# Beginning the layers' weight loads and the late loads on ScalarE's queue instead of SyncE's

## The chip, the core and the metric

The kernel runs on one core of one Trainium2 chip. The metric is the device time of one execution in microseconds (us), taken as the median of several runs. A core has five engines, each with an instruction list of its own that it works off in order: TensorE (PE in the profile), VectorE (DVE), ScalarE (ACT), GpSimd (POOL) and SyncE (SP). Any of them can wait for semaphores. Transfers (DMA) are begun by an instruction in one engine's list, here SP's or POOL's, go on that engine's queue, and are carried out by 16 transfer engines that all queues share.

## What is computed

The reference is a decoder of four layers with self-attention, cross-attention to a context of 77 rows and a gated feed-forward part, on two sequences of 512 rows and width 128, followed by four gated residual steps (the decoder itself, a quantised dense layer, a two-way cross-attention, and a mixture of four experts). Cut to what matters here:

```python
for l in range(4):
    h = rmsnorm(x, n1[l]); q, k, v = split(h @ Wqkv[l].T + bqkv[l])
    x = x + merge(softmax(rope(q) @ rope(k).T * s + causal) @ v) @ Wo[l].T + bo[l]
    h2 = rmsnorm(x, n2[l]); kc, vc = split(memory @ Wkv_c[l].T)
    x = x + merge(softmax((h2 @ Wq_c[l].T) @ kc.T * s + allowed) @ vc) @ Wo_c[l].T
    h3 = rmsnorm(x, n3[l])
    x = x + silu(h3 @ Wg[l].T) * (h3 @ Wu[l].T) @ Wd[l].T
x = rmsnorm(x, nf)
# ... then x0 + tanh(g0) * x, the dense layer, the two-way attention, the experts
```

There are 16 heads of width 8. All weights of a layer are fp32.

## The kernel before

Activations lie transposed, 128 features on the partitions and 512 rows along the free axis, one tile a sequence (b = 0, 1). The work is cut into pieces such as `("norm", b, 1)`, `("scores", b, g, v)` or `("w1", 1)`, and each piece has stages, one for each engine that works on it. `steps(b)` lists the pieces of a layer, `tail(b)` those behind the layers, each with the cost of every stage in us and the pieces that must be done before.

**The order is written out by a planner.** At build time `plan()` runs a list scheduler (`scheduled`) over these costs. Each engine takes, among the stages that could start within 0.2 us of the first (`PATIENCE`), the one with the earliest due time; the due times come from a plan of one sequence alone (`alone`), a period a layer, and tables of offsets (`SHIFT`, `SECOND`, `OF_LAYER`). For a piece whose last stage is on SP or POOL the planner adds a landing time (`LANDED`, else 2.3 us) before the followers may begin. The result sets three things: each engine's instruction list (`order`, `turns`), which of the eight PSUM banks a piece uses (`HOMES`), and how many filler matmuls TensorE gets ahead of a planned gap (`WARM`). On the chip only the order remains; semaphores do the rest.

**The pieces that the change touches.** W1 (query, key and value weights, 320 KB) with BV (64 KB), W2 (256 KB) and W3 (832 KB) each have one buffer. A layer's copy is loaded by SP when the last reader of the layer before is through: W1 when both `vals` pieces have been read by DVE (lines 884 to 888), W2 when `kvc` and both `oproj` have (889 to 892), W3 when both `down` have (893 to 896). `late` loads, once in layer 0, the weights for the part behind the layers: WX 512 KB, WP 1 MB, WV 2 MB, KW 32 KB (897 to 900). It waits for the mask steps, since WV's room holds the mask's working arrays before.

**What else is in SP's list**: the restacking of queries (`high`, `low`; line 776), constant or cross-attention rows (`fill`, 782), the row maxima `mt` that go into the stacked queries as extra rows (`mrow`, 879), and, after the last group of an attention, the regrouping of `oa` into `od` (the denominators, lines 805 and 883). POOL does the other half, `oa` into `on` (the numerators, line 1501), and the restacking of keys. ACT copies group results to `oa` (1366) and maxima to `mt` (1334), takes the exponentials (1362), the reciprocal of `od` by logarithm and exponential (`heads`, 1372 and 1374), the squares for a norm (1377) and the norm's root (1326, 1329). DVE takes the maxima (1683), and multiplies `on` by `od` (1690).

Of the kernel before, what the change touches and what calls it, by code (L numbers as in the profile page):

```python
# [28 lines left out]
B = 2  # L29
# [7 lines left out]
LAYERS = 4  # L37
# [55 lines left out]
    kclow=218.6, kvc=102.8, late=-11.3, low0=-73.0, low1=-24.1, low2=37.5, masks=368.9, mean=-5.3, moe=527.7,  # L93
# [29 lines left out]
    values1=(-33.7,15.8,23.4,0.0), w1=(12.9,-26.1,-23.2,0.0), w2=(20.6,-14.1,-21.8,27.7),  # L123
    w3=(-3.6,-3.7,4.6,-27.1))
AFTER_END = dict(pe=0.21, act=0.155, dve=0.135, sp=0.05, pool=0.05)
LANDED = dict(high=2.4, low=2.4, kchigh=2.4, kclow=2.4, mrow=2.3, fill=2.7, values=2.9, cvalues=2.9)
LANDING = 2.3
TABLE_LOAD = 1.28
TABLES = {name: "logexp" for name in ("norm", "scores", "cscores", "heads", "nf", "var", "s1", "s2")}
# [3 lines left out]
def steps(b):  # L133


    def unit(t, n):
        return n * (t + 2) * P / 2400 + 0.015, 2 * n * (t + 1) * P * 1.04e-3 + 0.065

    c = [(("norm", b, 1), [("pe", 0.87), ("act", 1.24), ("dve", 0.66)], [("down", b)])]
    for i in (1, 0):  # L140
        c += [(("rope", b, i), [("pe", 1.72), ("dve", 2.04)], [("norm", b, 1)]),
              (("high", b, i), [("dve", 1.06), ("pool" if i else "sp", 1.8)], [("rope", b, i)]),
              (("low", b, i), [("dve", 1.06), ("pool" if i else "sp", 1.8)], [("high", b, i, "dve")])]
    c += [(("vals", b), [("pe", 0.89), ("dve", 0.79)], [("norm", b, 1)])]
    for n, top, units, name, slots, values in ((1, "smax", S_UNITS, "scores", A_SLOTS, "values"),
                                               (2, "csmax", C_UNITS, "cscores", C_SLOTS, "cvalues")):
        if n == 2:
            c += [(("heads", b, 1), [("act", 1.18), ("dve", 0.61)], [("values", b, NG - 1)]),
                  (("oproj", b), [("pe", 0.87), ("dve", 0.74), ("act", 0.62)], [("heads", b, 1)]),
                  (("norm", b, 2), [("pe", 0.87), ("act", 1.24), ("dve", 0.66)], [("oproj", b)]),  # L150
                  (("qc", b), [("pe", 0.87), ("dve", 1.33)], [("norm", b, 2)]),
                  (("high", b, 2), [("sp", 1.8)], [("qc", b)]),
                  (("low", b, 2), [("dve", 1.06), ("sp", 1.8)], [("qc", b)])]
        before = [("masks", 0, 1)] + [("scores", b, g, v) for g in range(NG) for v in range(A_SLOTS)] if n == 2 else []
        c.append((("fill", b, n), [("sp", 0.75)], before))
        if n == 2 and b == 0:
            c += [(("masks", 0, k), [("dve", 3.0)], [("masks", 0, k - 1) if k else ("low", 0, 0, "dve")]) for k in range(2)]
        stacked = [("high", b, 0), ("low", b, 0), ("high", b, 1), ("low", b, 1)] if n == 1 else \
            [("high", b, 2), ("low", b, 2), ("kclow", 0), ("masks", 0, 1)]
        stacked.append(("fill", b, n))  # L160
        half = len(units) // PORTIONS
        for i, (t, _, k) in enumerate(units):
            pe, dve = unit(t, k) if n == 1 else (0.25, 0.71)
            c.append(((top, b, i), [("pe", pe), ("dve", dve)], stacked))
            if i % half == half - 1:
                c.append((("mrow", b, n, i // half), [("dve", 0.76), ("pe", 0.28), ("act", 0.48), ("sp", 0.75)],
                          [(top, b, k) for k in range(i - half + 1, i + 1)]))
        for g in range(NG):
            for v in range(slots):
                pe = (0.28 if v < 2 else 0.335) if n == 1 else 0.44  # L170
                c.append(((name, b, g, v), [("pe", pe), ("act", 0.91)], [("mrow", b, n, g // (NG // PORTIONS))]))
            last = [("sp", 0.75), ("pool", 0.0)] if g == NG - 1 else []
            c.append(((values, b, g), [("pe", 2.29 if n == 1 else 0.89), ("act", 0.5)] + last,
                      [(name, b, g, v) for v in range(slots)]
                      + [("vals", b) if n == 1 else ("kvc", 0)]
                      + ([(values, b, k) for k in range(g)] if last else [])))
    c += [(("heads", b, 2), [("act", 1.18), ("dve", 0.61)], [("cvalues", b, NG - 1)]),
          (("ocproj", b), [("pe", 0.87), ("dve", 0.7), ("act", 0.62)], [("heads", b, 2)]),
          (("norm", b, 3), [("pe", 0.87), ("act", 1.24), ("dve", 0.66)], [("ocproj", b)])]
    c += [(("ffn", b, i), [("pe", 1.72), ("act", 0.5), ("dve", 0.6)], [("norm", b, 3)]) for i in range(FC)]  # L180
    c += [(("down", b), [("pe", 3.44), ("dve", 0.7), ("act", 0.62)], [("ffn", b, i) for i in range(FC)])]
    if b == 0:
        c += [(("permute1", 0), [("pool", 0.85)], []), (("permute2", 0), [("pool", 0.45)], []),
              (("kvc", 0), [("pe", 0.8), ("act", 0.5)], [("permute2", 0), ("vals", 0)]),
              (("kchigh", 0), [("dve", 0.5), ("pool", 1.6)], [("kvc", 0)]),
              (("kclow", 0), [("dve", 0.5), ("pool", 1.6)], [("kchigh", 0, "dve")])]
    else:
        c += [(("w1", b), [("sp", 0.8)], [("vals", k) for k in range(B)]),
              (("w2", b), [("sp", 0.4)], [("kvc", 0)] + [("oproj", k) for k in range(B)]),
              (("w3", b), [("sp", 0.4)], [("down", k) for k in range(B)]), (("late", b), [("sp", 1.7)], [("smax", b, 0), ("masks", 0, 1)])]  # L190
    return c


# [35 lines left out]
           ("permute2", 0): [("w2", 1), ("kvc", 0)] + [("qc", b) for b in range(B)]}  # L229
EARLIER.update({("fill", b, 1): [("cscores", b, g, v) for g in range(NG) for v in range(C_SLOTS)] for b in range(B)})  # L230
ONCE = {"late", "masks"}


def kind(piece):
# [71 lines left out]
def scheduled(jobs, ahead, urgent, homes=None, patience=None):  # L306
# [36 lines left out]
    while waiting:  # L343
# [36 lines left out]
                banks[k] = seen  # L380
        if stage[j] == len(jobs[j]):
            waiting.remove(j)
            if engine in ("sp", "pool") and not name.startswith("permute"):
                seen += LANDED.get(name, LANDING)
            passed(j, None, seen)
    return begun
# [157 lines left out]
def build(nc, d, out):  # L544
    with ExitStack() as ctx:
# [276 lines left out]
        def _(sp):  # L822
# [38 lines left out]
            def do(piece, l):  # L861
# [12 lines left out]
                elif s == "low" and at[0] != 1:  # L874
                    restack_parts(sp, b, at[0], l, (1, 2))
                elif s == "mrow":
                    n, p = at
                    sp.wait_ge(W.free(piece, l), W.read(piece, l))
                    sp.dma_start(QST[b][MROW:P:MSTEP, p * PP2:(p + 1) * PP2, :], MT[b][:, p, :])\
                      .then_inc(m_landed[p][b], 16)  # L880
                elif s in ("values", "cvalues") and at[0] == NG - 1:
                    sp.wait_ge(W.free(piece, l), W.read(piece, l))
                    regroup(sp, b, OD, 1, den_landed[b])
                elif s == "w1" and l < LAYERS - 1:
                    for k in range(B):
                        sp.wait_ge(W.free(("vals", k), l), W.read(("vals", k), l))
                    sp.dma_start(W1[:, :], d["w1"][l + 1]).then_inc(s_w1, 16)
                    sp.dma_start(BV[:, :], d["bv"][l + 1]).then_inc(s_w1, 16)
                elif s == "w2" and l < LAYERS - 1:
                    for u in [("kvc", 0)] + [("oproj", k) for k in range(B)]:  # L890
                        sp.wait_ge(W.free(u, l), W.read(u, l))
                    sp.dma_start(W2[:, :], d["w2"][l + 1]).then_inc(s_w2, 16)
                elif s == "w3" and l < LAYERS - 1:
                    for k in range(B):
                        sp.wait_ge(W.free(("down", k), l), W.read(("down", k), l))
                    sp.dma_start(W3[:, :], d["w3"][l + 1]).then_inc(s_w3, 16)
                elif s == "late" and l == 0:
                    sp.wait_ge(s_mask, N_MASK)
                    for tile, name in late:
                        sp.dma_start(tile[:, :], d[name]).then_inc(s_late, 16)  # L900

            def rest(piece):
                s, b = piece[:2]
# [402 lines left out]
        def _(act):  # L1306
# [29 lines left out]
            def do(piece, l):  # L1336
# [38 lines left out]
                elif s in ("oproj", "ocproj", "down"):  # L1375
                    act.wait_ge(W.free(piece, l), W.read(piece, l))
                    nc.scalar.activation(SQR[b][:, :], X[b][:, :], ACT.Square).then_inc(sq_ready[b], 1)
                elif s == "ffn":
                    silu()
                    act.wait_ge(W.full(piece, l), W.count(piece, l))  # L1380
                    nc.scalar.activation(SG[b][:, at[0], :], W.at(piece, l)[:, 0:512], ACT.Silu)\  # L1381
                        .then_inc(silu_ready[b], 1)

            for i in range(2):
                u = ("rows", 0, i)
# [582 lines left out]
```

## Time and profile before

| | us |
|---|---|
| timed runs: median of 3 | 856.24 |
| lowest and highest | 852.53, 857.29 |
| the profiled execution's own time | 845.82 |
| its span, first to last instruction | 843.7 |
| busy in the span: TensorE | 703.4 (83%) |
| VectorE | 507.3 (60%) |
| ScalarE | 421.3 (50%) |
| GpSimd | 61.4 (7%) |

The busy share is an average over stages with different limits. The chain of work that ended last is followed back from the last instruction, at each step to what released it; its shares say what the time is made of. A transfer is shown twice: as the instruction that begins it, in SP's or POOL's time order, and as the time from there until it has landed.

### The profile page before, as it was taken

The page shows a single profiled execution, that of the slowest core. Times are in us where ns is not written, and L with a number is a line of the kernel's source. Part 1 is how long each engine was busy: PE and PEld are TensorE (multiplying, and loading weights), DVE is VectorE, ACT ScalarE, POOL GpSimd, SP SyncE. Part 2 cuts the span into 40 slices and gives each one's busy share as a digit, 9 for nine tenths or more (in the row PEclk, how much of TensorE's full clock was granted, in tenths as well). Part 3 has the DMA queues.
Part 4 walks back from the last instruction along what each step waited for, and adds up shares of the span by engine and source line. Part 5 has one row for each costly group of instructions (what it writes and reads, how often), then busy time and mean ns, then how long its engine had stood idle before and what let it go on. Part 6 is the DMA issues. An engine that isn't in the chain of part 4 may idle for free.

```text
span 843.7 us, 14193 instructions
## 1 busy us (share of the span) xinstructions
PE 703.4 (83%) x5797; PEld 325.8 (39%) x5799; DVE 507.3 (60%) x851; ACT 421.3 (50%) x576; POOL 61.4 (7%) x107
## 2 busy tenths in 40 slices
PE   4568578897878898978778998877799889899997
PEld 1334333333344433334444343334343325354443
DVE  5799823476898425769864165987633754732502
ACT  4117387563445773635557745365775545333200
POOL 3300100001110000110100001110000000000000
PEclk8759889999998999999999999999999999999999
DMA  5501711212131122211311213040122000000000
GB/s 125 160 21 46 240 40 46 78 32 79 54 96 35 40 60 57 63 54 48 96 36 41 77 40 108 12 118 10 42 60 64 21 25 18 0 1 0 13 0 13
DMA packets 32265, 45.77 MB, mean 54 GB/s; under 512 B 6832, under 2 KB 24240, under 8 KB 31946
## 3 DMA queue, kind: packets, MB, share of 16 engines
q1 hardware_dynamic: 27850, 33.43, 14.4%
q0 software_dynamic: 4352, 11.44, 4.6%
q8 instruction: 47, 0.77, 0.4%
q14 instruction: 16, 0.13, 0.0%
HBM read 12.37 MB, written 0.52 MB: 15 GB/s over the span
## 4 chain that ended last, share of the span: by engine, by line
PE 51%; DVE 25%; ACT 14%; issue 6%; DMA 3%; SPq 1%; ACTq 0%; another core or an unknown queue 0%; DVEq 0%
DVE mx L1683 14%; PE wide L1180 10%; ACT prob L1362 8%; PE wide L1290 7%; PE wide L929 4%; PE wide L1021 4%; PE wide L1298 3%; PE wide L1022 3%; PE wide L1120 3%; PE wide L957 2%; PE wide L1029 2%; PE wide L1199 2%; PE wide L972 1%; DMA od<-oa 1%; ACT ra L1326 1%
## 5 line engine op out<-in xcount | busy, mean ns | idle before, releaser
L1683 DVE TENSOR_REDUCE mx<-wide 128x2 f32<-128x768 f32 (+4 forms) x240 | 233.8, 1034 | 50.5 <-PE wide L1089 27.6
L1362 ACT ACTIVATE prob<-wide 128x1024 f32<-128x1024 f32 (+1 forms) x224 | 212.8, 1025 | 42.1 <-PE wide L1133 41.8
L1057 PE MATMUL wide<-kstack,qstack 64*128 64x512 bf16 (+3 forms) x512 | 69.1, 332 | 41.9 <-DVE mx L1683 19.8
L1120 PE MATMUL wide<-qstack,kstack 64*128 64x384 bf16 (+3 forms) x512 | 67.7, 340 | 28.2 <-DVE mx L1683 12.7
L1180 PE MATMUL wide<-prob,va 128*32 128x512 f32 (+3 forms) x1024 | 75.6, 435 | 6.7 <-ACT prob L1362 6.2
L957 PE MATMUL wide<-ident_bf 128*128 128x512 bf16 x301 | 75.2, 385 | 4.4 <-issue 4.4
L1366 ACT ACTIVATE oa<-wide 128x512 f32<-128x512 f32 x64 | 38.0, 598 | 59.7 <-PE wide L1180 59.7
L1334 ACT ACTIVATE mt<-wide 32x512 bf16<-32x512 f32 x32 | 18.6, 580 | 75.8 <-PE wide L1101 75.8
L1290 PE MATMUL wide<-qstack,wv_t 128*128 128x512 f32 x128 | 55.9, 593 | 0.6 <-DVE qstack L1821 0.6
L1690 DVE TENSOR_TENSOR on<-on,od 128x512 f32<-128x512 f32 x16 | 11.1, 691 | 75.0 <-ACT od L1374 70.5
L1180 PEld LDWEIGHTS wide<-prob,va 128*32 128x32 f32 x1024 | 31.7, 109 | 51.1 <-issue 35.8
L1057 PEld LDWEIGHTS wide<-kstack,qstack 64*128 64x128 bf16 x512 | 22.4, 98 | 70.3 <-DVE mx L1683 33.0
L957 PEld LDWEIGHTS wide<-ident_bf 128*128 128x128 bf16 x301 | 27.5, 98 | 52.3 <-issue 28.3
L1064 PE MATMUL wide<-tri_q,ident_halves 64*128 64x64 bf16 (+2 forms) x704 | 47.5, 216 | 0.0
L1133 PE MATMUL wide<-tri_k,ident_halves 64*128 64x128 bf16 (+1 forms) x640 | 45.7, 225 | 0.0
L1064 PEld LDWEIGHTS wide<-tri_q,ident_halves 64*128 64x128 bf16 x704 | 36.5, 103 | 16.4 <-issue 6.2
L1381 ACT ACTIVATE oa<-wide 128x512 f32<-128x512 f32 x32 | 19.1, 597 | 42.9 <-PE wide L1022 42.9
L929 PE MATMUL wide<-on,ones_d 128*128 128x512 f32 x52 | 30.3, 672 | 12.3 <-DVE on L1566 5.3
L776 POOL DMA_DIRECT2D kstack<-part x48 | 26.8, 564 | 171.3 <-DVE part L1652 165.4
L1021 PE MATMUL wide<-hn,w 128*128 128x512 f32 x64 | 33.7, 609 | 6.4 <-DVE mx L1683 3.5
L1120 PEld LDWEIGHTS wide<-qstack,kstack 64*128 64x128 bf16 x512 | 20.9, 102 | 46.8 <-ACT prob L1362 14.8
L1133 PEld LDWEIGHTS wide<-tri_k,ident_halves 64*128 64x128 bf16 x640 | 32.3, 106 | 17.2 <-issue 7.2
(213 smaller groups left out, 995.9 us busy)
## 6 DMA issues: line engine op xcount, KB each, us to landing
qstack<-part SPq DMA_DIRECT2D x96, 128.0 KB, 2.5
kstack<-part POOLq DMA_DIRECT2D x48, 128.0 KB, 3.3
od<-oa SPq DMA_DIRECT2D x16, 256.0 KB, 2.5
on<-oa POOLq DMA_DIRECT2D x16, 256.0 KB, 2.7
w<-in_w SPq DMA_DIRECT2D x4, 832.0 KB, 4.8
wv_t<-in_wv SPq DMA_DIRECT2D x1, 2048.0 KB, 11.6
w<-in_w SPq DMA_DIRECT2D x4, 320.0 KB, 2.9
qstack<-cross_rows SPq DMA_DIRECT2D x10, 128.0 KB, 3.2
```

Of the source, the lines that this page charges most:

```text
L929: pe.matmul(W.at(u, l)[0:lhsT.shape[1], 0:width], lhsT, rhs, start=True, stop=True)\
L957: pe.matmul(W.at(u, l)[:, 0:L].rearrange("p (n k) -> p n k", k=P), IDB[:, :], IDB[:, :].rearrange("p (n k) -> p n k", n=1).broadcast_to([P ...
L1021: pe.matmul(W.at(piece, l)[:, 0:512], w3(W_G + at[0]), HN[b][:, :], start=True, stop=True)
L1057: pe.matmul(slot[:, o:o + keys], QST[b][r, i0 + k, t * P:(t + 1) * P], KST[b][r, i0 + k, 0:keys], start=(k == 0), stop=False, skip_group_c ...
L1064: mm = pe.matmul(bank[:, :, o:o + HALF], IDH[r, c, :], repeated(TRIQ[r, own(a)], n), start=False, stop=True, skip_group_check=True)
L1120: pe.matmul(slot[:, o:o + L - kt * P], KST[b][r, i, kt * P:(kt + 1) * P], QST[b][r, i, kt * P:L], start=(c == 0), stop=False, skip_group_c ...
L1133: mm = pe.matmul(diagonal, IDH[r, c, :], tri, start=False, stop=True, skip_group_check=True)
L1180: mm = pe.matmul(W.at(u, l)[32 * j:32 * j + 32, kt * P:L], operand, probs, start=(kt == 0), stop=(kt == NT - 1 or s == "cvalues"))
L1290: mm = pe.matmul(W.at(u)[:, half * 512:(half + 1) * 512], WV[:, o:o + P], XM[b][:, e, :], start=(e == 0), stop=(e == NE - 1))
L1362: nc.scalar.activation(PR[0:rows, E.buffer(piece, l), :], W.at(piece, l)[0:rows, :], ACT.Exp, scale=SCALE).then_inc(W.free(piece, l), 1)
L1366: nc.scalar.activation(OA[b][:, at[0], :], W.at(piece, l)[:, 0:512], ACT.Copy)\
L1683: v.tensor_reduce(MX[b][:, p, t, :, i:i + n], banks.rearrange("p a (h k) -> p a h k", k=k), AX.X, ALU.max).then_inc(W.free(piece, l), 1)
```

## The change

The branches for `w1`, `w2`, `w3` and `late` leave SP's list and stand in ACT's, with the same waits, sources and destinations. In the planner the pieces' stage is ACT's, with lower costs, and their landing times are given; the rule that adds a landing time now names them, since it held for SP and POOL alone.

```diff
-LANDED = dict(high=2.4, low=2.4, kchigh=2.4, kclow=2.4, mrow=2.3, fill=2.7, values=2.9, cvalues=2.9)
+LANDED = dict(w1=3.5, w2=2.7, w3=4.8, high=2.4, low=2.4, kchigh=2.4, kclow=2.4, mrow=2.3, fill=2.7, values=2.9, cvalues=2.9)
...
-        c += [(("w1", b), [("sp", 0.8)], [("vals", k) for k in range(B)]),
-              (("w2", b), [("sp", 0.4)], [("kvc", 0)] + [("oproj", k) for k in range(B)]),
-              (("w3", b), [("sp", 0.4)], [("down", k) for k in range(B)]), (("late", b), [("sp", 1.7)], [("smax", b, 0), ("masks", 0, 1)])]
+        c += [(("w1", b), [("act", 0.2)], [("vals", k) for k in range(B)]),
+              (("w2", b), [("act", 0.1)], [("kvc", 0)] + [("oproj", k) for k in range(B)]),
+              (("w3", b), [("act", 0.1)], [("down", k) for k in range(B)]), (("late", b), [("act", 0.4)], [("smax", b, 0), ("masks", 0, 1)])]
...
+LOADS = {"w1", "w2", "w3", "late"}
...
-            if engine in ("sp", "pool") and not name.startswith("permute"):
+            if engine in ("sp", "pool") and not name.startswith("permute") or name in LOADS:
                 seen += LANDED.get(name, LANDING)
...
@@ SP's do(piece, l): the four branches are taken out @@
-                elif s == "w1" and l < LAYERS - 1:
-                    for k in range(B):
-                        sp.wait_ge(W.free(("vals", k), l), W.read(("vals", k), l))
-                    sp.dma_start(W1[:, :], d["w1"][l + 1]).then_inc(s_w1, 16)
-                    sp.dma_start(BV[:, :], d["bv"][l + 1]).then_inc(s_w1, 16)
...
@@ ACT's do(piece, l): the same four are put in @@
+                elif s == "w1" and l < LAYERS - 1:
+                    for k in range(B):
+                        act.wait_ge(W.free(("vals", k), l), W.read(("vals", k), l))
+                    act.dma_start(W1[:, :], d["w1"][l + 1]).then_inc(s_w1, 16)
+                    act.dma_start(BV[:, :], d["bv"][l + 1]).then_inc(s_w1, 16)
+                elif s == "w2" and l < LAYERS - 1:
+                    for u in [("kvc", 0)] + [("oproj", k) for k in range(B)]:
+                        act.wait_ge(W.free(u, l), W.read(u, l))
+                    act.dma_start(W2[:, :], d["w2"][l + 1]).then_inc(s_w2, 16)
+                elif s == "w3" and l < LAYERS - 1:
+                    for k in range(B):
+                        act.wait_ge(W.free(("down", k), l), W.read(("down", k), l))
+                    act.dma_start(W3[:, :], d["w3"][l + 1]).then_inc(s_w3, 16)
+                elif s == "late" and l == 0:
+                    act.wait_ge(s_mask, N_MASK)
+                    for tile, name in late:
+                        act.dma_start(tile[:, :], d[name]).then_inc(s_late, 16)
```

## Rows read from the trace of the kernel before

**Rows 1.** The page, its chain that ended last: shares of the span by engine

```profile
PE 51%; DVE 25%; ACT 14%; issue 6%; DMA 3%; SPq 1%; ACTq 0%; another core or an unknown queue 0%; DVEq 0%
```

**Rows 2.** The chain from 86 to 112: start, length, what, in us

```profile
93.97 12.38 DMA od<-oa
...
106.38 0.64 ACT od L1372
```

**Rows 3.** The page's transfers: count, KB each, median us from issue to landing

```profile
od<-oa SPq DMA_DIRECT2D x16, 256.0 KB, 2.5
on<-oa POOLq DMA_DIRECT2D x16, 256.0 KB, 2.7
```

**Rows 4.** SP's order of time, 86 to 112: start, length, line, transfer begun

```profile
88.60 0.36 SPq L900 DMA_DIRECT2D wx_t<-in_wx  x1
...
89.94 0.48 SPq L900 DMA_DIRECT2D kw_t<-in_kw  x1
90.53 1.25 SPq L782 DMA_DIRECT2D qstack<-cross_rows  x2
91.87 0.54 SPq L887 DMA_DIRECT2D w<-in_w  x1
...
92.97 0.64 SPq L879 DMA_DIRECT2D qstack<-mt  x1
93.97 0.60 SPq L805 DMA_DIRECT2D od<-oa  x1
```

**Rows 5.** One window: us, busy PE, PEld, DVE, ACT, POOL; PEclk, DMA share, GB/s

```profile
102.00:104.00 2.00, 0.00 (x0) 0.00 (x0) 1.72 (x5) 0.00 (x0) 0.00 (x0) 0.50 1.08 247
```

**Rows 6.** Transfers begun between 86 and 112 (median us to landing); POOL's issue of `on`

```profile
wv_t<-in_wv SPq DMA_DIRECT2D x1, 2048.0 KB, 11.6
...
qstack<-cross_rows SPq DMA_DIRECT2D x2, 128.0 KB, 12.8
...
on<-oa POOLq DMA_DIRECT2D x1, 256.0 KB, 8.5
...
94.56 0.57 POOL L805 DMA_DIRECT2D on<-oa  x1 [7.37 <-ACT oa L1366]
```

**Rows 7.** DVE's order of time: start, length, ..., idle before and its releaser

```profile
103.66 0.19 DVE L1618 TENSOR_TENSOR mpart<-mrest,mpart 128x32 bf16<-128x32 f32 x1
107.77 0.69 DVE L1690 TENSOR_TENSOR on<-on,od 128x512 f32<-128x512 f32 x1 [3.92 <-ACT od L1374]
```

**Rows 8.** TensorE's order of time, 100 to 113

```profile
104.91 0.61 PE L1120 MATMUL wide<-qstack,kstack 64*128 64x512 bf16 x2 [5.69 <-DMA qstack<-mt]
...
111.95 1.13 PE L929 MATMUL wide<-on,w 128*128 128x512 f32 x2
```

**Rows 9.** ACT's order of time, 86 to 112

```profile
88.93 1.94 ACT L1362 ACTIVATE prob<-wide 128x1024 f32<-128x1024 f32 x2
90.74 0.58 ACT L1334 ACTIVATE mt<-wide 32x512 bf16<-32x512 f32 x1
93.35 0.60 ACT L1366 ACTIVATE oa<-wide 128x512 f32<-128x512 f32 x1 [2.03 <-PE wide L1180]
```

**Rows 10.** Layer 1: ACT's copy to `mt`; waits from 244 to 252 (total, times, longest)

```profile
245.72 0.59 ACT L1334 ACTIVATE mt<-wide 32x512 bf16<-32x512 f32 x1 [3.27 <-PE wide L1101]
...
PEld wide L1120 <- DMA qstack<-mt: 0.8, 1, 0.8
```

**Rows 11.** W2 in layer 0: SP's issue, and ACT from there, no idle time

```profile
153.01 0.34 SPq L892 DMA_DIRECT2D w<-in_w  x1
...
154.14 0.63 ACT L1374 ACTIVATE od<-od 128x512 f32<-128x512 f32 x1
154.81 0.69 ACT L1326 ACTIVATE ra<-wide,eps 128x512 f32<-128x512 f32 x1
```

**Rows 12.** SP's three issues of W3, ends of layers 0, 1 and 2

```profile
223.31 0.37 SPq L896 DMA_DIRECT2D w<-in_w  x1
...
388.34 0.74 SPq L896 DMA_DIRECT2D w<-in_w  x1
...
548.75 0.37 SPq L896 DMA_DIRECT2D w<-in_w  x1
```

**Rows 13.** SP's waits over the span: total, times, longest

```profile
SPq L900 <- DVE cross_rows L1597: 13.6, 1, 13.6
```

More of the change, by code:

```diff
@@ L883, in do @@
                     regroup(sp, b, OD, 1, den_landed[b])
-                elif s == "w1" and l < LAYERS - 1:
-                    for k in range(B):
-                        sp.wait_ge(W.free(("vals", k), l), W.read(("vals", k), l))
-                    sp.dma_start(W1[:, :], d["w1"][l + 1]).then_inc(s_w1, 16)
-                    sp.dma_start(BV[:, :], d["bv"][l + 1]).then_inc(s_w1, 16)
[L889 to L900, printed above, removed]
             def rest(piece):
```

## Prediction

> **What bounds the kernel now.** I read the page first, for what the last chain of work is made of: TensorE holds about half of it, VectorE a quarter, ScalarE (ACT) 14%, and transfers only 3% [rows 1]. No single engine is the bound, so an edit that moves twelve weight transfers can pay only at a place where such a transfer, or the queue that it sits in, is itself on the chain. Then I read the chain in order of time around each issue that the change moves. One place stands out. In layer 0 a transfer `od<-oa` (SP's half of the regrouping behind the self-attention of sequence 0) begins at 93.97 us and holds the chain for 12.38 us, until ACT takes the logarithm of `od` at 106.38 [rows 2]. The same transfer has a median of 2.5 us over its 16 issues [rows 3]. That is almost half of all chain time put down to transfers.
>
> Why it is late is seen in SP's order of time [rows 4]: from 88.60 to 90.4 SP begins the four late loads (`wx`, `wp`, `wv`, `kw`: 512 + 1024 + 2048 + 32 KB), then the cross-attention rows, then W1 and BV of layer 1, then the row maxima `mt` at 92.97, then `od` at 93.97. `od` is behind all of it in one queue. The transfer engines are full meanwhile: share 1.08 still between 102 and 104 us, while TensorE does nothing and its granted clock stands at 0.50, which is the lower level, 1.2 GHz [rows 5]. Beside it lies the comparison on which this forecast rests: `on<-oa`, the same 256 KB from the same source, was begun by POOL on its own queue in the same stretch and took 8.5 us, while `wv` took 11.6 and the cross rows 12.8 [rows 6].
>
> **The change part by part.** It takes the issues of W1, BV, W2, W3 (layers 0 to 2) and of the late loads from SP and puts them, with their waits, into ACT's list, and so on ACT's queue. It takes away no byte and no instruction: 3 x 4 issues and 4 late ones move.
>
> *The od transfer, layer 0.* With the loads on another queue, `od` has only the cross rows and `mt` ahead of it; the cross rows no longer wait for four issues in front. The ends: at best it takes the 2.5 us of its median [rows 3], at worst 12.38 as now [rows 2]. Nearest is `on<-oa`, of the same size, at the same time, beside the same loads on a queue without them: 8.5 us [rows 6]. I take that. From 93.97 it lands at 102.5; I allow about half a us for `mt` and the longer list on ACT before it, 103.05, which is 3.3 us before 106.38 [rows 2]. What comes next: VectorE ends its own series of maxima at 103.85 [rows 7] and would take the product `on`*`od` at about 104.4 in place of 107.77 [rows 7], so it is no new bound for a gain of 3.3. TensorE waited 5.69 us for `mt` until 104.91, and its projection stands at 111.95 [rows 8]; both come earlier with the queue. Term: -3.3, from 0 to -7.3 (the lower end is worked out with the rivals).
>
> A rule speaks against this term. The Trainium skill ("DMA: Bandwidth & Descriptors", section "Issuing engines are not separate DMA queues") says that transfers begun by different engines run on the same 16 engines and interleave, and that spreading them saves only the time of the issue. By that rule taken alone the term would be zero. The same page (section "Queues, rings and completion order") has each transfer engine go round its queues packet by packet; by that a short transfer passes a long one on another queue, and the term stays. 8.5 against 12.4 us [rows 2, 6] speaks for the second, the full engines [rows 5] for the first; no run here yet shows ACT's queue.
>
> *Issues on ACT, layer 0.* The trace of before has no transfer begun by ACT, so its price is bounded by SP's rows: 0.36 to 0.54 us an issue [rows 4]; the lower end is the diff's own entry in the planner, 0.1 us each, which the trace doesn't show. Four late issues with W1 and BV cost 0.6 to about 2.7 us of ACT. They need the masks (SP's first late issue, 88.60, marks their end [rows 4]) and the `vals` of both sequences a little after, so they can go behind the exponentials that end at 90.87, ahead of or behind the copy to `mt` at 90.74 [rows 9]. ACT then sits idle for 2.03 us ahead of the copy to `oa` at 93.35, from which `od` starts [rows 9]. 90.87 + 2.7 + 0.6 gives 94.2 against 93.35: at SP's price the cover falls short by 0.8 us, at the planner's nothing shows. Term: 0 to +0.8; I take +0.3, as the half us above has part of it already.
>
> *W1 and BV, layers 1 and 2.* In layer 1 ACT is idle for 3.27 us ahead of the copy to `mt` at 245.72 [rows 10], so the wait for `vals` and two issues lie mostly there; at SP's price they run over by about 0.5. Against that W1 is no longer ahead of `mt` in SP's queue; TensorE waits for that `mt` only 0.8 us [rows 10]. Term: +0.5 to -0.8; I take -0.2. In layer 2 the same pair has no wait of TensorE behind it that I find: nothing. What is loaded is used a layer later, so its landing costs nothing by itself.
>
> *W2 and W3.* W2 needs the `oproj` result, whose square ACT itself takes, and goes behind that square. ACT has no idle time between there and the logarithm at 154.81 [rows 11], so 0.34 [rows 11] or less a time can show; in layer 0 and in layer 2, which looks alike, 0 to +0.7 together. I take +0.2. W3 goes behind the square of `down`; 0.37 to 0.74 us of issue [rows 12] beside VectorE's maxima, which hold the chain there: nothing, up to 0.3 if that cover goes.
>
> *SP and the written order.* SP loses 12 issues and three kinds of waits. The longest was 13.6 us for the masks [rows 13]; behind it stood the cross rows, used much later, and `mt`, already counted. The planner rebuilds all engines' lists from the new costs, landing times and engines. No row shows the new list. What a different list costs is bounded by layers of before that do the same work in slightly different order: from W3 to W3 one took 388.34 - 223.31 = 165.0 us, the next 548.75 - 388.34 = 160.4 [rows 12]. So up to 4.6 us a layer, either way; the value taken is 0, and the ends go into the range.
>
> *Sum.* -3.3 + 0.3 - 0.2 + 0.2 = -3.0 us. The profiled execution took 845.82 us (span 843.7 and 2.1 around it) and would take 842.8. The timed runs are slower: median 856.24, from 852.53 to 857.29, 10.4 above the profiled one. I put the difference on the median: **853.2 us**, 0.35% faster.
>
> **Rivals.**
>
> *The engines are the limit (no gain).* The late loads finish when the bytes are through, whoever begins them, and `od` lands with the last of them at about 106. For it: the share near 1 to the end [rows 5]. Against it: `on`, begun at 94.56, was there at 103.1, more than 3 us ahead of `od` [rows 2, 6]. Then only the issue costs are left, +0.3 to +0.8: 856.7 us. By the Trainium skill's rule cited above this is the outcome. The case that the loads move but land no differently is this one too.
>
> *The short transfers pass freely.* `od` lands in 2.5 us [rows 3]. From about 94.7 that is 97.2, and with ACT's two steps of 0.6 us [rows 2, 11] 98.5. VectorE then is the bound: `on`*`od` can't run before 103.85 [rows 7], the projection then at about 104.6 in place of 111.95 [rows 8]: -7.3. With the other terms -7.0: 849.2 us. For it: late loads on ACT begin some 2 us later than on SP, and the cross rows are through before them. Against it: the 8.5 us of `on` [rows 6].
>
> *The new list loses (slower).* Place: layers 1 to 3, where the planner's list is a little different for each. Price: 4.6 us for a layer that falls into the dearer arrangement [rows 12]. One such layer turns -3.0 into +1.6, so from the second on it decides: two give +6.2, 862.4 us. For it: every due time behind the first moved load can shift, and with it the choice between pieces that are ready together and the bank that a piece gets. Against it: costs move by about 1 us only, and two layers of the old list end within 3% of each other.
>
> *ACT stands at a wait.* If the new list puts the late loads ahead of the exponentials, ACT stops until the masks are done; SP spent 13.6 us on that wait [rows 13]. It decides from the point at which exponentials that ran before 88.60 are behind it: five of them at 0.97 us [rows 9] would cost 4.9, net +1.9: 858 us. Against it: the planner lets a load begin only when its own reckoning has the masks done.
>
> **How the numbers follow.** Forecast 0.45 (853.2), no gain 0.13 (856.7), free passing 0.17 (849.2), the list loses 0.20 (862.4), ACT stands 0.05 (858). The range takes the free passing less 2.4 us, half the spread of the timed runs, 846.8, and reaches up to just short of two lost layers, 861.0. An effect of 0.5%, 4.3 us, is about the least that a measurement of this kernel can tell from no change. Faster by more: all of free passing and 0.19 of the forecast, whose centre lies 1.3 us short of the line: 0.36. Slower by more: 0.19 of the list and 0.02 of ACT: 0.21. Between: 0.43.
>
> **What would show it.** `od` in layer 0 should take 7 to 10 us; 12 means shared engines, under 4 free passing. The gap of TensorE ahead of the second sequence's scores should shrink from 5.7 us to under 3. ACT's idle time ahead of `oa` should take up the loads' issues, whose length should lie between 0.1 and 0.5 us. W3 to W3 should stay at 160 to 165 us in both layers; if one of them is over 167, the list or an ACT wait lost what the queue gave. I would be wrong above all if the new list differs from the old one by more than the loads.

## The result, and the profile after

The changed kernel is slower: a median of 859.12 us over 20 runs beside 852.92 us over 20 runs of the kernel before; the ratio is 1.0065 with a 95% interval of 1.0044 to 1.0086, so 5.5 us, 3.8 to 7.3 (the ratio is not formed from the two medians, which lie 6.2 us apart). The forecast was 3 us faster.

The profiled execution of after took 857.27 us (span 855.2) against 845.82 of before, 11.5 us more. That overstates it. Before's profiled execution was quicker than the quickest of its 20 timed runs (849.18). Part of the difference of the two traces comes from stretches that the loads don't touch: between SP's issue of `od` at 519.44 and of the maxima at 548.01 all the other kernels of this study take 1.7 to 3.8 us longer than that one execution. So the traces are used below to see what is waited for, and the timed runs for how much it is.

Where the time went is read from the page first: queues (packets, MB, share of 16 engines) and the chain by engine.

```profile
q1 hardware_dynamic: 25546, 25.21, 11.4%
q10 hardware_dynamic: 2304, 8.23, 2.8%
...
PE 49%; DVE 26%; ACT 13%; issue 5%; DMA 5%; SPq 1%; ACTq 1%; another core or an unknown queue 0%; DVEq 0%
```

The change did what it says: 8.23 MB went over to a queue of ACT's own, q10. The chain's share of transfers rose from 3% to 5% and ACT's issuing (ACTq) now has 1% of it, where [rows 1] had none.

Layer 0, the place that the forecast rested on, in ACT's order of time (start, length, line; ACTq rows are the transfers that ACT begins), then SP's:

```profile
89.28 1.02 ACT L1346 ACTIVATE prob<-wide 128x1024 f32<-128x1024 f32 x1
90.12 1.98 ACTq L1370 DMA_DIRECT2D w<-in_w  x1
90.18 1.03 ACT L1346 ACTIVATE prob<-wide 128x1024 f32<-128x1024 f32 x1
92.12 0.46 ACTq L1371 DMA_DIRECT2D bv<-in_bv  x1
92.62 0.49 ACTq L1383 DMA_DIRECT2D wx_t<-in_wx  x1
93.14 0.45 ACTq L1383 DMA_DIRECT2D wp_t<-in_wp  x1
93.62 0.45 ACTq L1383 DMA_DIRECT2D wv_t<-in_wv  x1
94.11 1.52 ACTq L1383 DMA_DIRECT2D kw_t<-in_kw  x1
95.68 0.59 ACT L1318 ACTIVATE mt<-wide 32x512 bf16<-32x512 f32 x1 [4.46 <-issue]
96.17 0.57 ACT L1350 ACTIVATE oa<-wide 128x512 f32<-128x512 f32 x1
107.10 0.63 ACT L1356 ACTIVATE od<-od 128x512 f32<-128x512 f32 x1 [10.36 <-DMA od<-oa]
```

```profile
89.52 1.25 SPq L783 DMA_DIRECT2D qstack<-cross_rows  x2
96.29 0.63 SPq L880 DMA_DIRECT2D qstack<-mt  x1
96.96 0.59 SPq L806 DMA_DIRECT2D od<-oa  x1
```

Six issues keep ACT's list from 90.12 to 95.63, and the copies to `mt` and `oa` stand behind them: `mt` ends 4.9 us later than in [rows 9], `oa` 2.8. So SP, which is free, begins `od` at 96.96 and not at 93.97 [rows 4], and it lands after 10.11 us. ACT starts on it at 107.10 against 106.38 [rows 2]. The transfers begun in the same stretch, as in [rows 6]:

```profile
wv_t<-in_wv ACTq DMA_DIRECT2D x1, 2048.0 KB, 12.8
...
od<-oa SPq DMA_DIRECT2D x1, 256.0 KB, 10.1
on<-oa POOLq DMA_DIRECT2D x1, 256.0 KB, 8.7
```

The second place was not in the forecast: the ends of layers 0, 1 and 2, where W3 is loaded. The chain that ended last has a transfer there that is not on the chain of before:

```profile
224.86 4.87 DMA qstack<-mt
...
391.80 4.96 DMA qstack<-mt
...
555.87 4.61 DMA qstack<-mt
```

For the first of them SP's, ACT's and TensorE's rows side by side, then the TensorE row of before for the same scores:

```profile
224.86 0.65 SPq L880 DMA_DIRECT2D qstack<-mt  x1
...
225.10 0.34 ACTq L1379 DMA_DIRECT2D w<-in_w  x1
...
229.78 0.58 PE L1104 MATMUL wide<-qstack,kstack 64*128 64x512 bf16 x2 [2.06 <-DMA qstack<-mt]
```

```profile
225.72 0.39 PE L1120 MATMUL wide<-qstack,kstack 64*128 64x512 bf16 x2 [0.31 <-DVE mx L1683]
```

In before SP begins the maxima at 222.56 and W3 behind them, 0.75 us later, at 223.31 [rows 12], on one queue; TensorE takes the scores at 225.72, 3.2 us after the maxima's start, and what it waited for is VectorE. In after W3 begins 0.24 us after the maxima (0.11 and 0.12 at the other two places), while SP is still busy with theirs for 0.65; the 32 KB of maxima now take 4.9 us beside W3's 832 KB, and TensorE stands for 2.06. It then runs for a while at the lower of its two clocks (granted 0.50 from 230 to 231 us, which is 1.2 GHz), so the first two matmuls of these scores take 0.58 us and not 0.39, and the loss is longer than the wait. The window from 230 to 235 (us; busy PE, PEld, DVE, ACT, POOL; PEclk, DMA share, GB/s) has a mean granted clock of 0.67 in after, shown first, and 1.00 in before:

```profile
230.00:235.00 5.00, 5.00 (x34) 2.58 (x31) 0.52 (x2) 3.77 (x4) 0.00 (x0) 0.67 0.00 0
```

```profile
230.00:235.00 5.00, 4.28 (x41) 1.84 (x43) 4.72 (x8) 2.76 (x4) 0.00 (x0) 1.00 0.01 3
```

### The profile page after: what moved, and what is told of

Read it like the earlier page. It is cut to its first block, busy times and chain, and to the rows that moved or that the text cites. A ratio compares the mean times of both kernels' runs of the same rounds, so it can differ in the third digit from the quotient of the medians.

```text
span 855.2 us, 14193 instructions
## 1 busy us (share of the span) xinstructions
PE 712.1 (83%) x5797; PEld 328.5 (38%) x5799; DVE 506.3 (59%) x851; ACT 421.9 (49%) x576; POOL 60.9 (7%) x107
## 3 DMA queue, kind: packets, MB, share of 16 engines
q1 hardware_dynamic: 25546, 25.21, 11.4%
q10 hardware_dynamic: 2304, 8.23, 2.8%
## 4 chain that ended last, share of the span: by engine, by line
PE 49%; DVE 26%; ACT 13%; issue 5%; DMA 5%; SPq 1%; ACTq 1%; another core or an unknown queue 0%; DVEq 0%
DVE mx L1684 13%; PE wide L1164 8%; ACT prob L1346 7%; PE wide L1274 6%; PE wide L913 4%; PE wide L1005 4%; PE wide L1013 3%; PE wide L1006 3%; PE wide L1282 3%; PE wide L1104 2%; PE wide L1183 2%; DMA qstack<-mt 2%; PE wide L956 2%; PE wide L941 1%; ACT ra L1310 1%
## 5 line engine op out<-in xcount | busy, mean ns | idle before, releaser
L1104 PE MATMUL wide<-qstack,kstack 64*128 64x384 bf16 (+3 forms) x512 | 69.5, 348 | 30.5 <-DMA qstack<-mt 10.4
L1005 PE MATMUL wide<-hn,w 128*128 128x512 f32 x64 | 35.5, 638 | 6.4 <-DVE mx L1684 3.5
L1703 DVE TENSOR_TENSOR oa<-oa,wide 128x512 f32<-128x512 f32 x32 | 21.8, 685 | 30.4 <-ACT oa L1365 30.4
## 6 DMA issues: line engine op xcount, KB each, us to landing
wv_t<-in_wv ACTq DMA_DIRECT2D x1, 2048.0 KB, 12.8
```

The costliest lines, as they stand in the source:

```text
L1005: pe.matmul(W.at(piece, l)[:, 0:512], w3(W_G + at[0]), HN[b][:, :], start=True, stop=True)
L1104: pe.matmul(slot[:, o:o + L - kt * P], KST[b][r, i, kt * P:(kt + 1) * P], QST[b][r, i, kt * P:L], start=(c == 0), stop=False, skip_group_c ...
```

## The experiments

**How they are made.** Each is timed beside the kernel before on the same chip. The runs below come from three chips, so two kernels are compared through their ratios to before. To keep the planner out of it, most kernels have the plan of before (lists, banks, fillers untouched) and only move named loads from SP's list into ACT's, each behind a named piece; ACT gets the branches of the diff, word for word.

```diff
+MOVED = {(("w3", 1), 0): (("down", 1), 0), ...}   # load: the piece of ACT's list that it stands behind
 def order(engine):
...
+    if engine == "sp":
+        jobs = [j for j in jobs if j not in MOVED]
+    if engine == "act":
+        for load, behind in MOVED.items():
+            jobs.insert(jobs.index(behind) + 1, load)
```

**All loads on ACT, the plan of before** (`m_all`). `MOVED` has the ten loads, at the places that they have in the changed kernel's list.

> All loads that the change moves begin on ACT, at the places that they have there in the changed kernel, but every other instruction list, the banks and the fillers are those of the kernel before. Theory A (W3 on another queue runs beside the row maxima that stood ahead of it in SP's queue): as slow as the changed kernel, 5 to 7 us over before; the maxima at the ends of layers 0 to 2 land in 4.6 to 5.0 us. Theory B (ACT is held by its issues and waits in layer 0, and by W2): the same 5 to 7 us. Theory C (the planner's other banks and the one swap of TensorE make the difference): within 1.5 us of before, so a ratio under 1.002.

Measured: 1.0067 (1.0041 to 1.0094), the changed kernel's own 1.0065 again. Theory C falls: with lists and banks of before the loss is the same. (The lists of the changed kernel and of before differ in little: SP's, ACT's and VectorE's are the same but for the loads, TensorE's has one maximum step moved by three places in layer 2, POOL's one copy by one.) The maxima land in 5.01, 4.67 and 5.20 us.

**Only W3 on ACT** (`m_w3`, `m_w3_again`: the same kernel, twice). `MOVED` has W3 of layers 0 to 2, behind `down`.

> The kernel before with nothing but W3 (three transfers) begun by ACT, behind the square of the feed-forward result; lists otherwise as before. Theory A: 5 to 7 us over before, three losses of about 2 us each, with the maxima landing 4.6 to 5.0 us after SP begins them. Theory B: ACT's issue of about 0.35 us lies beside TensorE and VectorE there, so 0 to 1 us. Theory C: 0.

> The same kernel as the run with only W3 on ACT, to tell whether W3 alone costs. In its trace two of three maxima landed late (4.96 and 4.56 us), one not, while the timed runs showed 0.9 us. Theory A in a mended form (a race of two transfers begun 0.1 to 0.25 us apart, lost most times, 2 us a loss): 2 to 5 us over before. Rival E (W3 costs only together with the other moved loads): within 1 us of before.

Measured: 1.0011 (0.9988 to 1.0034), then 1.0046 (1.0019 to 1.0072), together about 2.4 us. The first agrees with theory B's 0 to 1 us and not with A's 5 to 7; the second is within that of the mended theory A and outside that of E. The two intervals overlap, and the two traces do not tell the runs apart. At the ends of layers 1 and 2 the maxima took 4.96 and 4.56 us in the one, 4.94 and 4.77 in the other, with a wait of TensorE of 1.5 to 1.9 us. At the end of layer 0 they did not, in either (three rows of the first, then ACT's of the second):

```profile
221.75 0.65 SPq L892 DMA_DIRECT2D qstack<-mt  x1
...
221.99 0.38 ACTq L1408 DMA_DIRECT2D w<-in_w  x1
...
224.91 0.39 PE L1133 MATMUL wide<-qstack,kstack 64*128 64x512 bf16 x2 [0.31 <-DVE mx L1713]
```

```profile
226.75 0.39 ACTq L1408 DMA_DIRECT2D w<-in_w  x1
```

The same 0.24 us as in the changed kernel lie between the two issues, and here the maxima come through in 3.16 us or less. It is a race. Over the four traces with W3 at this place (changed kernel, `m_all` and these two) it is lost in 10 of 12: in all eight where 0.11 or 0.12 us lie between, in two of four where it is 0.24. The packets in the traces show how. A transfer is carried out in packets, here 40 for the maxima and 144 for W3; the times are us from SP's issue of the maxima, read to about 0.1:

| place | W3 issued | the maxima's packets move | W3's first packet |
|---|---|---|---|
| before, three ends (both on SP) | 0.74 to 0.75 | 1.2 to 1.8 | 1.7 to 2.1, behind all of the maxima's |
| after and `m_all`, end of layer 0 | 0.24 | 3.2 to 4.6 | 1.2 |
| the eight places at 0.11 or 0.12 | 0.11 to 0.12 | 3.3 to 4.5 | 1.0 |
| both runs of W3 alone, end of layer 0 | 0.24 | 1.2 to 1.6 | 1.4 to 1.5 |

Whichever is there first goes first. Undisturbed, the maxima's first packet moves 1.2 us after SP's issue, W3's 0.9 to 1.0 us after ACT's. Where W3's come before, no packet of the maxima moves, on a queue of their own, until W3's are well on the way: 91 of them in after up to 228.05 us, then the first of the maxima. In the two places that were won, W3's first packet came later, 1.2 to 1.3 us after its issue. There it was the first transfer that ACT began in the whole kernel; that this is the reason is a guess.

**All but W3 on ACT** (`m_no_w3`). `MOVED` without W3.

> W1, BV, W2 and the late loads begun by ACT, W3 by SP as before; lists otherwise as before. Theory A: within 1.5 us of before, since layer 0 came out even (od begins 3 us later on the record of the changed kernel and lands 0.4 us later). Theory B: 4 to 7 us over before. Theory C: 0.

Measured: 1.0011 (0.9988 to 1.0035). Theory A's number, not B's: with SP beginning W3 the loss is gone within the interval, 4.8 us under `m_all`, though `od` begins at 95.94 and lands only after 11.46 us.

**Only the late loads on ACT** (`m_late`). `MOVED = {late: behind ("scores", 0, 3, 4)}`.

> Only the four late loads begun by ACT, behind the exponentials of sequence 0's last group, W1 and BV stay on SP; lists otherwise as before. If the late loads' length on ACT is that of SP (1.7 us), od begins at about 94.5 and, by the prediction's 8.5 us, lands at 103: 2.5 to 3.5 us under before. If the full transfer engines alone decide, od lands at 106 to 107 whatever its queue: within 1 us of before.

Measured: 0.9994 (0.9972 to 1.0017), no gain. ACT's issues in order of time, and the transfer from the chain that ended last (start, length):

```profile
89.55 2.44 ACTq L1410 DMA_DIRECT2D wx_t<-in_wx  x1
92.03 0.50 ACTq L1410 DMA_DIRECT2D wp_t<-in_wp  x1
92.56 0.45 ACTq L1410 DMA_DIRECT2D wv_t<-in_wv  x1
93.04 0.56 ACTq L1410 DMA_DIRECT2D kw_t<-in_kw  x1
```

```profile
94.94 11.05 DMA od<-oa
```

`od` begins at 94.94, about where the prediction had it, with none of the late loads in its queue (W1 and BV landed by 95.2), and still takes 11.05 us. This is what fells the forecast's main term, apart from the length of ACT's issues. The packets show where the time goes, in `m_late` as in after. In after SP's queue, with `mt` begun at 96.29 and `od` at 96.96, moved none up to 100 us, while ACT's moved 186 (1.51 MB). From then on each queue moved about as many packets as the others, but packets of unequal size (packets, MB in 4 us):

| | the loads, ACT's queue | `on`, POOL's queue | `mt` and `od`, SP's queue |
|---|---|---|---|
| after, 101 to 105 us | 77, 1.16 | 66, 0.26 | 77, 0.11 |
| `m_late`, 99 to 103 us | 76, 1.23 | 65, 0.26 | 71, 0.10 |

**W3 later in ACT's list** (`m_all_w3_later`). As `m_all`, with W3's three entries changed (shown for any layer l), so that it stands one piece later, behind the norm:

```diff
-    (("w3", 1), l): (("down", 1), l),
+    (("w3", 1), l): (("norm", 1, 1), l + 1),
```

> As the run with all loads on ACT at the changed kernel's places, but W3 stands two pieces later in ACT's list, behind the norm of sequence 1 (about 3.5 us after SP begins the row maxima, in place of 0.1 to 0.25). W3 is still on ACT's queue and ACT still issues it. Theory A (W3 runs into the maxima): the loss goes, within 2 us of the run without W3 on ACT, ratio 1.000 to 1.003; the first scores behind the maxima wait for VectorE again and not for the transfer. Rival D (it is the sum of ACT's issues, whichever, that costs): stays at 5 to 7 us over before.

Measured: 1.0027 (1.0003 to 1.0052) against 1.0067, so 3.4 us came back, by the two intervals uncertain by about 3, with W3 still on ACT's queue and issued by ACT. So it is not the queue as such that costs. The wait is gone, VectorE is what TensorE waits for again (its row of the scores first), and W3 is begun 3.3 us after the maxima, which began at 225.48 (ACT's row, second):

```profile
228.63 0.39 PE L1140 MATMUL wide<-qstack,kstack 64*128 64x512 bf16 x2 [0.31 <-DVE mx L1720]
```

```profile
228.82 0.34 ACTq L1415 DMA_DIRECT2D w<-in_w  x1
```

**Layer 0's loads behind the copy to `oa`, on ACT** (`m_behind_oa`). As `m_no_w3`, with W1 of layer 0, and so the late loads behind it, two pieces later:

```diff
-    (("w1", 1), 0): (("scores", 0, 3, 4), 0),
+    (("w1", 1), 0): (("values", 0, 3), 0),
```

> As the run without W3 on ACT, but in layer 0 W1, BV and the late loads stand behind the copies to the maxima's tile and to oa, so that SP begins od at about 94 us and not at 95.9. If ACT's length of issue (some 5 us) is what took the gain of the od term: od lands at 103 to 104.5, 2 to 3 us under the run without W3 on ACT, 1 to 2.5 us under before. If the full engines decide: od lands at 106 again, no change.

Measured: 0.9913 (0.9882 to 0.9943), 7.4 us under before, more than was expected. `od` does not land at 103 but before 98:

```profile
93.73 0.39 ACTq L1403 DMA_DIRECT2D w<-in_w  x1
...
95.09 0.54 ACTq L1416 DMA_DIRECT2D wx_t<-in_wx  x1
...
96.83 0.51 ACTq L1416 DMA_DIRECT2D kw_t<-in_kw  x1
97.89 0.63 ACT L1389 ACTIVATE od<-od 128x512 f32<-128x512 f32 x1 [3.62 <-DVE mx L1717]
```

```profile
od<-oa SPq DMA_DIRECT2D x1, 256.0 KB, 3.6
on<-oa POOLq DMA_DIRECT2D x1, 256.0 KB, 5.1
```

`od` begins at 94.29, 0.8 us before the first late load and ahead of the bulk, and the same 3.6 MB on the same queue then leave it nearly alone.

**The late loads in quiet stretches, all on SP** (`quiet`).

```diff
@@ SP: late is taken out of layer 0; WX and KW go behind W2, WV and WP behind the small tables @@
+                    if l == 0:
+                        for tile, name in late[:2]:      # WX, KW
+                            sp.dma_start(tile[:, :], d[name]).then_inc(s_late, 16)
...
+                    if b == 1:
+                        for tile, name in late[2:]:      # WV, WP
+                            sp.dma_start(tile[:, :], d[name]).then_inc(s_experts, 16)
```

> The kernel before, all on SP, with the late loads taken out of the way: WX and KW behind W2 in layer 0, WV and WP behind the small tables of sequence 1 after the layers, with a semaphore of their own. Only W1 and BV of layer 1 stay ahead of od. If the late loads are what holds od: od lands in 2.5 to 4 us, and layer 0 gains up to the 7.3 us of the prediction's bound, so 4 to 7 us under before (ratio 0.992 to 0.995). If something else takes the place: under 2 us.

Measured: 0.9927 (0.9891 to 0.9963), 6.2 us under before, as expected; `od` lands in 2.51 us, and W1 in front of it costs nothing that shows.

**The loads behind `od`, on SP** (`sp_behind_od`). No queue is changed; in SP's list the late loads and W1 stand behind `od` and not ahead of it.

```diff
+    if engine == "sp":
+        loads = [(("w1", 1), 0), (("late", 1), 0)]
+        jobs = [j for j in jobs if j not in loads]
+        k = jobs.index((("values", 0, NG - 1), 0)) + 1
+        jobs[k:k] = loads
```

> The kernel before, every load on SP, with one thing moved: the late loads, W1 and BV of layer 0 stand behind od in SP's list and not ahead of it. If the order of begin is all that counts: od lands in 2.5 to 5 us, 5 to 7.5 us under before, as the run with the loads on ACT behind the copy to oa; the queue then needs no change. If a queue of its own is what helps the loads pass: 0 to 3 us under before.

Measured: 0.9925 (0.9897 to 0.9952), 6.4 us under before. SP's rows:

```profile
94.70 0.59 SPq L811 DMA_DIRECT2D od<-oa  x1
95.39 0.54 SPq L893 DMA_DIRECT2D w<-in_w  x1
...
98.24 0.44 SPq L906 DMA_DIRECT2D kw_t<-in_kw  x1
```

`od` takes 2.5 us, `on` beside it on POOL's queue 3.6. The order of begin is what counts; ACT's queue isn't needed for it.

**All on ACT with both places mended** (`m_all_fixed`): W1 and the late loads behind `oa`, W3 behind the norm.

> All loads on ACT as in the changed kernel, with its two places mended: layer 0's loads behind the copy to oa, W3 behind the norm. If these two places are the whole loss: od lands in about 3.6 us, no wait for the maxima behind W3, 5 to 8 us under before, within 2 us of the run with W3 left on SP. If ACT's queue costs elsewhere too (W2, the remaining W1): 2 to 4 us worse than that run.

Measured: 0.9905 (0.9869 to 0.9940), 8.1 us under before and within a us of the run with W3 left on SP. The two places are the whole loss that can be measured, where a remainder of up to some 3 us would not show; W2 and the other W1 on ACT cost nothing beyond that. It, `m_behind_oa`, `quiet` and `sp_behind_od` beat both kernels; their intervals overlap, so which of them is best stays open.

Layer 0 over all kernels, from SP's order of time (us; the last column is the time from the issue of sequence 0's second maxima, near 74 us, to that of sequence 1's second, near 113):

| kernel | late loads begin | `od` begins | `od` takes | maxima to maxima |
|---|---|---|---|---|
| before | ahead, SP | 93.97 | 12.38 | 38.53 |
| after | ahead, ACT | 96.96 | 10.11 | 39.02 |
| `m_all` | ahead, ACT | 95.86 | 11.45 | 39.27 |
| `m_no_w3` | ahead, ACT | 95.94 | 11.46 | 39.32 |
| `m_late` | ahead, ACT | 94.94 | 11.05 | 38.29 |
| `m_all_w3_later` | ahead, ACT | 97.70 | 11.31 | 39.27 |
| `m_w3` | ahead, SP | 93.91 | 12.48 | 38.63 |
| `m_w3_again` | ahead, SP | 95.82 | 11.38 | 37.64 |
| `m_behind_oa` | behind, ACT | 94.29 | 3.6 | 31.52 |
| `m_all_fixed` | behind, ACT | 95.27 | 3.4 | 32.06 |
| `sp_behind_od` | behind, SP | 94.70 | 2.5 | 31.47 |
| `quiet` | elsewhere, SP | 94.13 | 2.5 | 31.51 |

## Why the prediction was wrong

**The bound and the place were right.** The stall of `od` in layer 0 was worth what the prediction gave as its lower end: 7.3 us there, 7.0 us from maxima to maxima in three of four kernels that remove it (6.5 in the fourth), 6.2 to 8.1 us in the timed runs. What was wrong is that this change would remove any of it.

**The term of the od transfer failed (-3.3 taken, about +0.5 in the trace of after: 39.02 against 38.53; two other traces with these loads on SP have 38.63 and 37.64, so it is nothing that can be told).** Three steps of it went wrong.

*The nearest row was the wrong one to take.* The prediction priced `od` on a queue of its own by POOL's `on`, 8.5 us [rows 6], and concluded that a short transfer passes a long one on another queue. `od` on a queue without the late loads took 11.05 us in `m_late`, 11.46 in `m_no_w3` and 10.11 in after, near the 11.4 to 12.5 behind them. The other end of the range, no gain, was the right one. The traces show why `on` was no measure for it, although it has the same 256 KB: it is some 2 us quicker in all these traces too (8.7 to 9.4 against 10.1 to 11.5). The queues move about the same number of packets, and those of `on` are larger, 0.26 MB in 66 against 0.11 MB in 77 for `mt` and `od`. The rule that the prediction set against its term, in the Trainium skill's "DMA: Bandwidth & Descriptors" (section "Issuing engines are not separate DMA queues"), that a transfer's issuing engine changes the time of the issue and not the sharing of the engines, agrees with these runs (10.1 to 12.5 us on either queue with the loads ahead, 2.5 to 3.6 on either with them behind). The rival with this mechanism, that the engines are the limit and `od` lands with the last of the loads at about 106, came true; the prediction gave it 0.13.

*The loads' start was left out.* On ACT the large loads begin later, and so they end later. The prediction counted some 2 us for this, and as help for `od`. It was more: `wv` (2 MB) was begun at 89.47 by SP in before, at 93.62 by ACT in after and at 92.56 in `m_late`. With 11.6, 12.8 and 12.5 us to land it was through at 101.1, 106.4 and 105.1, and `od` came in right behind it in the two kernels with ACT, at 107.1 and 106.0.

```profile
89.47 0.43 SPq L900 DMA_DIRECT2D wv_t<-in_wv  x1
```

```profile
wv_t<-in_wv ACTq DMA_DIRECT2D x1, 2048.0 KB, 12.5
```

What `od` would take on a queue of its own beside loads begun as early as SP begins them was not tried.

*ACT's list ahead of `oa`.* The prediction priced six issues on ACT at 0.6 to 2.7 us from SP's rows and found 2.03 us of cover. They took 5.5, the first of it beside a running exponential: the first 1.98, `kw` 1.52, the others 0.45 to 0.49. In `m_late` and `m_no_w3` the first took 2.44 and 2.02. So `od` began 3 us later. In after this ate what a shorter landing brought (10.11 in place of 12.38). `m_late`, with 1 us of delay only, shows that a short list alone doesn't bring the gain.

**W3: "nothing, up to 0.3" failed; it is the largest part of the loss.** The step looked at ACT's 0.37 us of issue beside VectorE's maxima. That was right by itself (0.33 to 0.34 us, no wait of ACT). What it left out is what the old place did: begun 0.75 us behind the maxima [rows 12], W3 moved its first packet after their last. Read as a rival, it was in rows that the prediction showed: 832 KB begun at 223.31, with TensorE's next scores needing the 32 KB begun just before. Its price: 3.4 us of the 5.7 come back when W3 is begun 3.3 us later on the same queue, 4.8 when SP begins it; 2.4 us are lost, in the mean of the two runs, when W3 alone is moved, where one of three places was won. By their intervals these are uncertain by 1.5 to 3 us each, so that W3 alone and all but W3 make 3.3 of the 5.7 us together is no contradiction, and no proof that the rest comes from the place that was won. What is left over between `m_all_w3_later` (1.0027) and before is 2.3 us with an interval of 0.3 to 4.4; the trace of after has half a us for it in layer 0, 0.7 to 0.8 in `m_all`, `m_no_w3` and `m_all_w3_later`, and more was not told apart.

**The other terms.** W1 and BV in layers 1 and 2, W2: about nothing was forecast, and `m_all_fixed` is level with `m_behind_oa`. ACT did issue W1 ahead of `mt` in layer 1 (0.33 and 0.59 us, from 250.02), within the idle time that the prediction named. The rival of a new list was given 0.20 and was the only case that put the time above 859; the sign came out its way, but its mechanism did not happen: `m_all` has the old lists and the whole loss. (SP loses 16 issues, 12 of the weights and 4 late ones, where the prediction in one place says 12.) The rival that ACT stands at the masks' wait did not happen either: the first issue at 90.12 follows the `vals` copies, after the masks.

**What was to be looked for.** `od` in 7 to 10 us: 10.11, at the edge. The gap ahead of the second sequence's scores under 3 us: 4.9. Issues of 0.1 to 0.5 us: most, but not the first (1.98) and `kw` (1.52). W3 to W3: 166.8 and 164.1 us, against 165.0 and 160.4 before, just short of the 167 that was to mean a loss, since it falls in every layer and not in one; some 2 us of the second lie in the stretch where before's trace was unusually quick.

**The size of the base.** The prediction put its difference on a median of three, 856.24; that of 20 runs is 852.92. The range of 846.8 to 861.0 holds the measured 859.12; the sign was wrong.

## What to carry to other kernels

A load that stands behind a short transfer in one engine's list is begun at least the length of that issue later, here 0.75 us; in another engine's list it may come 0.1 us later, and then its packets can be the first to move. So before a large load goes to another engine's queue, look which short transfer stood ahead of it and who waits for that one. When the transfer engines are full, a short transfer beside a large one is helped by beginning it first, or by beginning the large one in a quiet stretch (2.5 to 3.6 us here), more than by a queue of its own (10.1 to 11.5 against 11.4 to 12.5). Transfers put in a compute engine's list hold what stands behind them there for the time of their issue, so they go behind the piece that others wait for.

## What was not expected of the hardware

The first transfer that ACT began in layer 0 took 1.98 to 2.44 us to issue in every kernel where it came while SP was beginning the cross rows (SP's 1.25 us from 89.52 in after), and 0.33 to 0.39 us for the same W1 elsewhere (93.73 in `m_behind_oa`, 250.02 in after). `kw`, of 32 KB, took 1.52 us in after and 0.45 to 0.56 in the other four kernels where it stands at this place. Whether the two engines wait for each other while issuing was not tried.

The order of the issues does not set the order of the packets: in ten places W3's packets, issued 0.11 to 0.24 us after the maxima's on another queue, moved first, and the 32 KB then waited for most of the 832 KB, 4.6 to 5.2 us to landing in place of at most 3.2. Beside the loads of layer 0 SP's queue moved as many packets as ACT's (77 each in 4 us in after), a tenth of the bytes since its packets are smaller; but before that it had moved none for over 3.5 us from the issue.
